# One-hot matrices built four tiles at a time, edge tiles laid out two groups ahead, and other work moved between the two edge loops of a graph network

## The edit

- The one-hot tiles `hot_b` and `low_hot` change their layout from tile by tile to node by node with the four tiles innermost. One VectorE instruction over 512 elements a partition builds each, where four instructions over 128 did. The numbers that they are compared with are a bf16 pattern in PSUM (`iota_ps`, now in the bank of `psE`), which TensorE writes by four transposes before the loop, and again at iteration 34; between iterations 27 and 34 the bank is used for other things, and a copy in SBUF (`iota4`) is read instead. That copy, and what the transposes read, are made by VectorE at the start of the kernel.
- ScalarE lays out the tiles of a group two groups ahead, at the end of the group's work, and not one group ahead between the exponentials and the copy of the turned one-hots.
- Between the loops GpSimd multiplies the sums by the inverse weights for all parts but the first. VectorE finishes scale and shift of a part right after the next part's addition. ScalarE splits its activations in two halves with a copy of turned activations between.
- TensorE's products with zeros become 44 before the first part (32 before), 12 after it (16 before), and 2 behind each later group of four blocks but the last two.

```diff
     LAST_TURNS = [(max(b0, NORMS[-1][0]), b1) for b0, b1 in TURN4 if b1 > NORMS[-1][0]]
-    SPIN = 32
+    SPIN = 44
     BACK = P * NCOL // LANE
...
-        stage = sb("stage", [P, 2, UNIT, D])
+        stage = sb("stage", [P, D])
         centre = sb("centre", [P, NS])
         hT = sb("hT", [D, 2, P])
-        low_hot = sb("low_hot", [P, GRP, P], BF16)
-        bkt_hot = sb("bkt_hot", [P, GRP, NS], BF16)
+        low_hot = sb("low_hot", [P, P, GRP], BF16)
+        bkt_hot = sb("bkt_hot", [P, NS, GRP], BF16)
+        iota4 = sb("iota4", [P, P, GRP], BF16)
+        iota_w = sb("iota_w", [P, GRP, P], BF16)
+        quarter = sb("quarter", [P, 1])
+        quarter_i = sb("quarter_i", [P, 1], I32)
...
         hot = sb("hot", [P, 4, GRP, P])
-        hot_b = sb("hot_b", [P, 4, GRP, P], BF16)
+        hot_b = sb("hot_b", [P, 4, P, GRP], BF16)
...
         psD = ps("psD")
-        iota_ps = psD[:, P:P + NS]
         psE = ps("psE")
+        iota_flat = psE[:, 0:2 * P].bitcast(BF16)
+        iota_ps = iota_flat.rearrange("p (n t) -> p n t", t=GRP)
         row_bank = [psE, psA[0], psA[1]]
...
+        def weighted_sums(b0, b1):
+            return (T1[:, b0:b1, :].rearrange("p b (h d) -> p b h d", h=HEADS),
+                    sums[:, b0:b1, 0:D].rearrange("p b (h d) -> p b h d", h=HEADS),
+                    sums[:, b0:b1, D:MSG].rearrange("p b (h a) -> p b h a", a=1).to_broadcast([P, b1 - b0, HEADS, DH]))
...
             rows_to_float()
+            pool.wait_ge(s_inverse, 1)
+            for b0, b1 in NORMS[1:]:
+                nc.gpsimd.tensor_tensor(*weighted_sums(b0, b1), ALU.mult).then_inc(s_weighted, 1)
             for h in range(2):
...
             def attention(i, first, last=False):
-                slots = load_slots(i * TPI + GRP, TPI)
+                slots = load_slots(i * TPI + 2 * GRP, TPI)
                 for g in range(GPI):
...
                                          ACT.Exp).then_inc(s_weight, 1)
-                    if not (last and g == GPI - 1):
-                        lay_out(1 - p, G0 + 1, slots[g * GRP:(g + 1) * GRP], first and g == 0)
                     act.wait_ge(s_hotp, G0 + 3)
...
                     widen((g + 2) % 4, G0 + 2, first and g < 2)
+                    if not (last and g >= GPI - 2):
+                        lay_out(p, G0 + 2, slots[g * GRP:(g + 1) * GRP], False)
...
                     act.wait_ge(s_part[0], G0 - (GPI - 1))
-                nc.scalar.copy(hot[:, place, :, :], hot_b[:, place, :, :]).then_inc(s_wide, 1)
+                nc.scalar.copy(hot[:, place, :, :], hot_b[:, place, :, :].rearrange("p n t -> p t n")).then_inc(s_wide, 1)
...
             act.wait_ge(s_slot0, 2)
-            lay_out(0, 0, load_slots(0, GRP), True)
+            places = load_slots(0, 2 * GRP)
+            for n in range(2):
+                lay_out(n, n, places[n * GRP:(n + 1) * GRP], True)
             attention(0, True)
...
-            def activate1(n):
-                act.wait_ge(s_scale1, n + 1)
-                for b in range(*NORMS[n]):
+            def activate1(b0, b1):
+                for b in range(b0, b1):
                     ins = nc.scalar.activation(H[:, b, :], X[:, b, :], ACT.Relu, scale=scale_n[:, b:b + 1],
                                                bias=shift_n[:, b:b + 1])
-                ins.then_inc(s_act[1], 1)
+                return ins
...
             act.wait_ge(s_list1, 16)
+            root_of1(0)
+            act.wait_ge(s_scale1, 1)
+            activate1(*NORMS[0]).then_inc(s_act[1], 1)
             kept_t = kept_u = 0
-            root_of1(0)
-            activate1(0)
-            keep_turned4(0)
-            kept_t = 1
-            for n, (b0, b1) in enumerate(NORMS):
-                if n + 1 < len(NORMS):
-                    root_of1(n + 1)
-                if n + 2 < len(NORMS):
-                    activate1(n + 1)
-                while kept_t < len(TURN4) and TURN4[kept_t][1] <= b1:
+            for n in range(1, len(NORMS) + 1):
+                turned_by = NORMS[n - 1][1]
+                if n < len(NORMS):
+                    root_of1(n)
+                if n < len(NORMS) - 1:
+                    b0, b1 = NORMS[n]
+                    act.wait_ge(s_scale1, n + 1)
+                    activate1(b0, (b0 + b1) // 2)
+                    if kept_t < len(TURN4) and TURN4[kept_t][1] <= turned_by:
+                        keep_turned4(kept_t)
+                        kept_t += 1
+                    activate1((b0 + b1) // 2, b1).then_inc(s_act[1], 1)
+                while kept_t < len(TURN4) and TURN4[kept_t][1] <= turned_by:
                     keep_turned4(kept_t)
...
                 for j in range(GRP):
-                    mm = nc.tensor.transpose(turned_hot[g % 2][:, j * P:(j + 1) * P], hot_b[:, g, j, :], ident_b[:])
+                    mm = nc.tensor.transpose(turned_hot[g % 2][:, j * P:(j + 1) * P], hot_b[:, g, :, j], ident_b[:])
                 mm.then_inc(s_hotp, 1)
...
                     for j in range(GRP):
-                        mm = nc.tensor.matmul(psD[:, 0:NS], low_hot[:, j, :], bkt_hot[:, j, :],
+                        mm = nc.tensor.matmul(psD[:, 0:NS], low_hot[:, :, j], bkt_hot[:, :, j],
                                               start=False, stop=False, skip_group_check=True)
...
             nc.tensor.matmul(psD[:, 0:NS], zero_b[:], zero_b[:, 0:NS], start=True, stop=False, skip_group_check=True)
+            def turn_iota():
+                for n in range(GRP):
+                    mm = nc.tensor.transpose(iota_flat[:, n * P:(n + 1) * P], iota_w[:, n, :], ident_b[:])
+                mm.then_inc(s_iota4, 1)
+            pe.wait_ge(s_edge0, len(ROW_PARTS))
+            turn_iota()
             turn_hot(0, 0)
...
+            pe.wait_ge(s_iota_read, 1)
             turn_list_rows(0)
...
                                  ).then_inc(s_tile[0], 1)
+            pe.wait_ge(s_kept, 4)
+            turn_iota()
             with pe.Fori(SECOND + 7, ITERS) as i:
...
             products4(0)
-            spin(SPIN // 2)
+            spin(12)
             turn4(1)
...
                 products4(t)
+                if t + 2 < len(TURN4):
+                    spin(2)
             for g in range(GROUPS):
...
             nc.vector.tensor_copy(iota_b[:], iota_n[:])
+            nc.vector.tensor_copy(iota4[:], iota_n[:].rearrange("p (n t) -> p n t", t=1).to_broadcast([P, P, GRP]))
+            v.link(nc.vector.tensor_scalar(quarter_i[:], lane_i[:], GRP.bit_length() - 1, None, ALU.arith_shift_right))
+            v.link(nc.vector.tensor_copy(quarter[:], quarter_i[:]))
+            for n in range(GRP):
+                nc.vector.tensor_scalar(iota_w[:, n, :], ones[:], quarter[:, 0:1], float(n * P // GRP), ALU.mult, ALU.add)
...
-            v.link(nc.vector.tensor_copy(iota_ps, iota_n[:, 0:NS]))
-            nc.vector.memset(key_l[:, NT:NTP], float(2 * P))
+            nc.vector.memset(key_b[:, NT:NTP], float(2 * P))
             dve.wait_ge(s_act0, len(CHUNKS))
...
                                                ALU.logical_shift_right, ALU.bitwise_and))
-                nc.vector.tensor_tensor(key_l[:, at], key_l[:, at], node_i[:, at], ALU.add).then_inc(s_edge0, 1)
+                nc.vector.tensor_tensor(key_b[:, at], key_l[:, at], node_i[:, at], ALU.add).then_inc(s_edge0, 1)
...
-            def one_hots(k, g, i, off):
+            def one_hots(g, i, off):
                 for j in range(GRP):
-                    ins = nc.vector.tensor_scalar((hot if k else hot_b)[:, g, j, :], (iota_n if k else iota_b)[:],
+                    ins = nc.vector.tensor_scalar(hot[:, g, j, :], iota_n[:],
                                                   key_l[:, bass.ds(i * TPI + (off * GRP + j), 1)], None, ALU.is_equal)
-                ins.then_inc(s_hot[k], 1)
+                ins.then_inc(s_hot[1], 1)
+            def four(columns, at, width):
+                return columns[:, bass.ds(at, GRP)].rearrange("p (n t) -> p n t", n=1).to_broadcast([P, width, GRP])
+            def tile_one_hots(g, at, nodes):
+                nc.vector.tensor_tensor(hot_b[:, g, :, :], nodes, four(key_b, at, P), ALU.is_equal).then_inc(s_hot[0], 1)
...
-            def attention(i, first):
+            def attention(i, first, nodes=iota_ps):
...
                     ahead = (g + 3) % 4
-                    def one_hot(j):
-                        return nc.vector.tensor_scalar(hot_b[:, ahead, j, :], iota_b[:],
-                                                       key_l[:, bass.ds(i * TPI + ((g + 3) * GRP + j), 1)], None, ALU.is_equal)
-                    def low_one_hot(j):
-                        return nc.vector.tensor_scalar(low_hot[:, j, :], iota_b[:],
-                                                       low_b[:, bass.ds(i * TPI + (g * GRP + j), 1)], None, ALU.is_equal)
...
                         dve.wait_ge(s_degmm, G0)
-                    columns = bkt_b[:, bass.ds(i * TPI + g * GRP, GRP)].rearrange("p (c a) -> p c a", a=1)
```

(71 more changed lines are left out.)

## The program it belongs to

```python
# layer 0: attention over the edges (rows = src, cols = dst), 4 heads of 24
h = relu(layernorm(x))
q = (h[rows] @ qW).reshape(e, HEADS, dh)
k = (h[cols] @ kW).reshape(e, HEADS, dh)
v = (h[cols] @ vW).reshape(e, HEADS, dh)
exp_s = exp(clip(einsum('ehd,ehd->eh', q, k), -10.0, 10.0))
w = exp_s / (segment_sum(exp_s, rows, num_segments=n)[rows] + 1e-08)
x = x + h + segment_sum(w[:, :, None] * v, rows, num_segments=n).reshape(n, d)
# layer 1: graph convolution on the same edges, plus their loops
h = relu(layernorm(x))
g = h @ W_gcn
deg = segment_sum(ones_like(dst), dst, num_segments=n)      # loops added
agg = segment_sum(g[src] * (dinv[src] * dinv[dst])[:, None], dst, num_segments=n)
x = x + h + mish(agg + b_gcn + h @ W_lin + b_lin)
```

## Where the time went without the edit

| what | before |
|---|---|
| median of the runs | 2450.13 us (2448.64 to 2450.38) |
| the profiled execution | 2454.6 us, span 2452.5 us |
| busy PE, DVE, ACT, POOL | 1411.7, 1611.3, 856.0, 1598.6 us |
| 832 gathers of the first loop (L491) | 789.4 us busy, mean 949 ns |
| 832 gathers of the second loop (L506) | 787.9 us busy, mean 947 ns |
| first gather of each loop begins | 266.34 us, 1388.54 us |
| DVE busy, 900 to 1150 us and 1240 to 1290 us | 209.96 of 250 us, 42.83 of 50 us |
| granted TensorE clock, 1332 to 1340 us, 1368 to 1388 us | 1.00, 0.50 |

### Its profile

The page is one execution under the profiler, slowest core; times in us unless marked ns, Lnnn a source line. Parts: engine busy times, 40 slices in busy tenths (PEclk is TensorE's granted clock), DMA queues, the critical chain, the costliest instruction groups (busy, mean ns, idle before and its releaser), DMA issues.

```text
span 2452.5 us, 44834 instructions
## 1 busy us (share of the span) xinstructions
PE 1411.7 (58%) x7749; PEld 1257.2 (51%) x7750; DVE 1611.3 (66%) x6604; ACT 856.0 (35%) x2683; POOL 1598.6 (65%) x1695
## 2 busy tenths in 40 slices
PE   0255677777777777878777645444554444344443
PEld 0133577666667766777776544444443333333332
DVE  9999778787878877888888544444444344334344
ACT  8752356666656544555555300000002200020002
POOL 0000677777777777777774277777777777777774
PEclk9966566766666666777777555555555555555555
DMA  2011322222222222222221211111111111111112
GB/s 58 2 47 47 86 79 79 79 78 78 78 79 79 80 80 80 79 79 79 79 79 44 54 39 39 39 39 40 39 39 40 39 40 39 39 40 39 39 39 65
DMA packets 91727, 140.65 MB, mean 57 GB/s; under 512 B 41200, under 2 KB 64112, under 8 KB 91664
## 3 DMA queue, kind: packets, MB, share of 16 engines
q0 software_dynamic: 67120, 124.14, 19.0%
q1 hardware_dynamic: 23552, 14.73, 2.0%
q10 hardware_dynamic: 992, 1.14, 0.1%
HBM read 128.85 MB, written 11.05 MB: 57 GB/s over the span
## 4 chain that ended last, share of the span: by engine, by line
POOL 35%; issue 21%; DVE 21%; ACT 8%; PE 6%; ACTq 4%; DVEq 3%; DMA 1%; POOLq 0%; SPq 0%
POOL arena L506 31%; DVE arena L1207 4%; DVE arena L1208 4%; DVE sums L1445 4%; ACT arena L653 3%; POOL arena L491 3%; PE psC L987 2%; ACT src_i L697 2%; ACTq L647 2%; PE psB L957 2%; DVE low_hot L1468 1%; DVE hot_b L1463 1%; DVE dst_i L1516 1%; DVEq L1437 1%; DVE src_i L1497 1%
## 5 line engine op out<-in xcount | busy, mean ns | idle before, releaser
L506 POOL DMA_INDIRECT arena<-g_table,pair x832 | 787.9, 947 | 321.2 <-issue 318.1
L491 POOL DMA_INDIRECT arena<-kv_table,partner x832 | 789.4, 949 | 253.5 <-issue 244.0
L1116 PE MATMUL psC<-arena,hot 128*128 x1760 | 441.2, 433 | 577.1 <-SPq L434 551.0
L1116 PEld LDWEIGHTS psC<-arena,hot 128*128 128x128 f32 x1760 | 391.8, 329 | 632.3 <-issue 632.3
L1445 DVE TENSOR_TENSOR sums<-sums,psC 128x100 f32 (+1 forms) x1760 | 442.9, 252 | 408.2 <-PE psC L1116 312.1
L987 PE MATMUL psC<-dst_i,hot 128*128 128x100 f32 x1760 | 358.1, 368 | 133.7 <-DVE dst_i L1516 132.4
L987 PEld LDWEIGHTS psC<-dst_i,hot 128*128 128x128 f32 x1760 | 313.0, 268 | 155.5 <-issue 134.6
L957 PE MATMUL psB<-Q,hotT 128*128 x1768 | 353.4, 366 | 54.6 <-DVE src_i L1480 52.9
L957 PEld LDWEIGHTS psB<-Q,hotT 128*128 128x128 f32 x1768 | 324.9, 275 | 68.9 <-issue 67.4
L653 ACT COPY arena<-arena 128x192 f32 x880 | 244.1, 348 | 125.4 <-issue 85.3
L1429 DVE TENSOR_SCALAR hot<-iota_n,key_l 128x128 f32<-128x128 f32 x880 | 200.5, 300 | 111.5 <-issue 111.5
(11 more groups left out here) (228 smaller groups left out, 1640.0 us busy)
## 6 DMA issues: line engine op xcount, KB each, us to landing
arena<-kv_table,partner POOLq DMA_INDIRECT x832
arena<-g_table,pair POOLq DMA_INDIRECT x832, 2.4
kv_table<-hot SPq DMA_DIRECT2D x10, 480.0 KB, 2.9
g_table<-arena SPq DMA_DIRECT2D x10, 240.0 KB, 2.3
out_x<-arena SPq DMA_DIRECT2D x3, 576.0 KB
list<-pair ACTq DMA_DIRECT2D x1, 832.0 KB, 3.4
rows<-list SPq DMA_DIRECT2D x1, 768.0 KB, 5.1
out_x<-arena SPq DMA_DIRECT2D x1, 528.0 KB
```

What stands on the lines that cost most here:

```text
L491: nc.gpsimd.indirect_dma_start(out=kv_ring[:, n % RING, :], out_offset=None, in_=table, in_offset=bass.IndirectOffsetOnAxis(ap=partner[:, ...
L506: nc.gpsimd.indirect_dma_start(out=ring[:, n % RING, :], out_offset=None, in_=table, in_offset=bass.IndirectOffsetOnAxis(ap=pair1[:, n, 1: ...
L1116: mm = nc.tensor.matmul(psC[p][:, j * D:(j + 1) * D], hot[:, g, j, :], row, start=True, stop=True)
```

## Expected

GpSimd's gathers were taken to bound both edge loops, with gains only outside them: 2450.1 - 8 (tail) - 5 (between the loops) + 1.5 (start) = 2438.6 us. Predicted 2438.5 us, between 2429 and 2448 us.

## Measured

About level: a run takes 0.23% less time than it did.

The changed kernel takes 2445.4 us, median of 12 runs (2444.25 to 2446.44), against 2449.95 us before (12 runs, 2446.3 to 2454.37). The ratio is 0.9977, with a 95% interval from 0.9969 to 0.9985: faster by 4.6 us, or 0.2%. The traced execution of the changed kernel took 2444.35 us with a span of 2442.4 us, that of the kernel before 2454.6 us with a span of 2452.5 us.

The account below looks back on a forecast made before the run.

Parts of the forecast that it names:

- Gathers bound both loops: Both edge loops: GpSimd's gathers, about 1.25 us each, set the pace; faster one-hots gain nothing over 1,042 us of gathers.
- three groups: End of the first loop: compute lags the gathers by some three groups, so the division starts 24.6 us after the last.
- The tail: Last gather of the first loop to the division: faster one-hots and the earlier layout end it 8 us sooner.
- Between the loops: Division to the second loop's first gather, 55 us: VectorE loses about 5 us of multiplications; 5 us taken off.
- The start: Before the edges land, VectorE has only 0.28 us to spare; the new constants cost about 1.5 us on the path.
- The rival of disturbed gathers: Gathers: wide bf16 operations or their layout slow them 2%, 21 us, giving about 2459 us; chance of slower 0.08.

## Looking back

### Where the prediction failed and where it held

The prediction said 2438.5 us, by 8 us from a shorter tail, 5 us from the stage between the loops and 1.5 us lost at the start. The measured median is 2445.4 us: faster, as said, but by 4.6 us and not by 11.5. The step that failed is the one between the loops: "VectorE loses about 5 us of multiplications ... I take 5 us off here". That stage got longer, by 1.6 us in the first pair of traces and by 5.4 in the second. The term for the tail was mis-sized the other way, and the pace of the gathers, which was put at nothing, moved the time by 5.3 us between two traces of the changed kernel.

**The main cause of the outcome.** The gain comes from one part of the change, the tiles laid out two groups ahead, and the whole change has less than half of it. With that part alone in the kernel before, the time was 2437.3 us against 2451.2 us, ratio 0.9946 (0.9933 to 0.9960), a gain of 13.9 us; the whole change has 0.9977 (0.9969 to 0.9985), and 0.9986 (0.9977 to 0.9995) when it was timed again. It works by the tail, the time between the end of the first loop's last gather and the division of the sums: 24.6 and 24.3 us in two traces of before, 12.9 us with the layout alone moved, 12.4 us in two traces of the changed kernel, 25.75 us in the changed kernel with the layout put back (2463.6 us against 2454.4 us, slower than before).

**Gathers bound both loops: right for the stream, not for the compute.** From the first gather to the end of the last the first loop took 1042.58 us before and after, so faster compute can gain only behind the last one, and it did. But before, the compute was no fixed "three groups" behind. A group took 4.99 us of compute on average up to the 145th of 220, more than the 4.77 us at which the kernel with only the layout moved took them, and 4.43 us after that; the lag against that kernel grew to 26 us at the 140th group (exponentials at 972.7 us for 946.3) and shrank to 13 us at the last.

**The tail: direction right, size and cause off.** Forecast 8 us less, measured 12.1. I put 0.4 us a group down to the wide one-hots and saw the layout as a help. The wide one-hots save more than I said (two of 0.416 us for eight that took 1.76 us together, 0.9 us a group), and the tail gains nothing by it: with them and the old layout it is 25.75 us, without them and with the new layout 12.89 us. What made the lag was the order in which VectorE's score, ScalarE's exponentials and copies, and VectorE's next products wait for each other; whether it was moving the copies to the end of the group's work that ended it, or laying out two groups ahead, wasn't told apart. I worked out 0.69 us for a wide one-hot from a row of 384 f32 elements in 558 ns, which in proportion is 0.74 us; both are far off, since bf16 elements go faster. The Trainium skill, in "VectorE: DVE Perf Modes", section "Why PSUM operands drop a tier", says that an operand in PSUM caps bf16 work at its 2x mode through one port and f32 work at 1x. The 416 ns for 512 bf16 elements agree with a mode above 1x: by VectorE's clock of 0.96 GHz in the Trainium skill ("VectorE: DVE Perf Modes", section "The TRN2 errata"), 512 cycles would be an estimated 533 ns. They don't show what PSUM costs, since between iterations 27 and 34, with the table read from its copy in SBUF, the same instruction took 416 to 417 ns.

**Between the loops: wrong.** Forecast 5 us less; measured 56.7 and 58.0 us in two traces of the changed kernel against 55.1 and 52.6 before. With this stage put back to the old one in the changed kernel it takes 52.0 us. I took the multiplications off VectorE and left out what they do where they went. GpSimd's five products last 8.87 us, and while they run most of VectorE's instructions with two inputs in SBUF are held up: an addition of 384 elements took 2.05 us for 0.56, one on four elements 1.73 us for 0.16. With the products back on VectorE these durations came back, the first part's variance was ready 5.8 us earlier, and the stage took 54.3 us. The Trainium skill, in "SBUF — State Buffer", section "SBUF: two separate sides", says that a VectorE instruction with two SBUF inputs and a GpSimd instruction that reads SBUF exclude each other for a whole instruction. The trace agrees: GpSimd's products took 1.48 and 2.0 us each, VectorE's held instructions 0.9 to 2.05 us, and its statistics, with one input, kept their 0.74 us.

How much of the time this costs is known only roughly. With GpSimd's products the stage took 55.0 to 58.0 us in four traces, without them 52.0 to 55.1 in five, and two traces of the unchanged kernel lie 2.5 us apart, with the granted clock at 0.50 to the end in the slower one and up to 1.00 in the faster. The remaining 2.3 us, between 54.3 us with only the products moved back and 52.0 us with the whole stage as before, lie with the zero products, ScalarE's new order and VectorE's later scale and shift, or with that spread; they weren't told apart. The zero products kept the clock at 1.00 from 1364 us, with 1.74 us for four blocks where they took 2.50; but at 0.50 they cost 0.85 us for each four blocks, and 12 of them stood on the chain for 3.72 us. With their number put back the stage took 55.0 us, so no gain by them is seen.

**The start: right.** Forecast 1.5 us, measured 1.0 to 1.6 us in the first gather's start. The constants have to be made before the sort, and only 0.28 us were free there.

**The rival of disturbed gathers: not settled.** A loss of 2%, 21 us, is ruled out. A small one is not: in four of the six traces of kernels with wide one-hots the first loop's gathers took 1044.9 to 1045.3 us, and in the two others, and in all three traces without wide one-hots, 1041.2 to 1042.9. The changed kernel has one trace of each kind, so wide one-hots alone don't make the slower pace; whether they make it likelier stays open.

**What the parts cost.** Between the trace with the layout alone moved (span 2435.4 us) and the first one of the whole change (2442.4 us) lie 7.0 us: 1.1 at the start, 1.4 in the first gathers, -0.5 in the tail, 4.6 between the loops, 0.4 in the rest. To the second trace of the whole change (2449.1 us) it is 13.7 us, of which 5.9 lie between the loops and 7.0 in the pace of the gathers of both loops. The start and the hold-up of VectorE have a cause that is shown above; the pace has none.

**A trace is one execution.** The first two traces differ by 10.1 us and the medians by 4.6. The traced execution of before lay 4.65 us above its median; a second one took 2450.8 us, with nearly the same tail and 2.5 us less between the loops.

### What to carry to other kernels

When a loop waits for a stream, ask what stands behind the stream's last piece, and look for the ring of engines that makes this lag: moving a copy within the ring gave 13.9 us, while halving the one-hots' time on an engine in the ring gave nothing. Work moved to GpSimd isn't free for VectorE: before it is moved, see which of VectorE's instructions beside it read two tensors from SBUF. Where a change has several parts, time the one that the trace supports by itself: here it was 8 us faster than the whole (by the ratios, 0.9946 for 0.9977).

### What the runs showed that I had not expected

The gathers of one kernel come at two paces. In the changed kernel's first trace the first loop's gathers took 1042.58 us and the rest after the second loop's first gather 1063.37 us; in its second trace 1045.05 and 1066.15 us, with the mean gather at 952 ns for 949 in the first loop and 950 for 946 in the second. Over all nine traces the first stretch is either 1041.2 to 1042.9 or 1044.9 to 1045.3 us, and the rest 1062.9 to 1064.0 or 1065.7 to 1066.2 us, always both low or both high. Since one kernel shows both, it isn't the code alone; it is 5.3 us of 2445, more than the whole change gained. The share of time in which the DMA engines are busy doesn't mark it: from 1420 to 2400 us it was 0.16 and 0.17 in the two traces of before, which both have the faster pace, and 0.19 with the layout alone moved, the fastest of all. What sets the pace stays open, and also whether it is chance that the three traces without wide one-hots have the faster one.
